# Block 14's routing ahead of the first tile table, early marks, and the second transposes in one group

## The edit

Five things change. The marks are issued at the start of the kernel instead of ahead of the first add. In the last block's turn VectorE computes block 14's gates and places ahead of the table of the first tiles (the places came behind the last attention add before), and TensorE counts block 14's choices behind the first output projection instead of behind the second. VectorE's step for the lower half of the second attention product stands in the middle of the table. In the turns of blocks 1 to 14 all four second transposes stand in one group, the first two in the PSUM banks of the attention product; the projections 4 and 5 follow in one group, then the logits. ScalarE's copy of projection 5 stands ahead of its copies of chunks 2 and 3.

```diff
+    pv_banks = [pv[:, OCT // 2 * i:OCT // 2 * (i + 1)].rearrange("p t c w -> p (t c w)") for i in range(2)]
+
+    def t2_bank(r, c):
+        if isinstance(r, int) and r >= NB - 2:
+            return gp[:, 0 if r == NB - 1 else c % 2, :]
+        return pv_banks[c] if c < 2 else gp[:, c % 2, :]
...
# ScalarE
-            bank = 0 if known(r) and r == NB - 1 else c % 2
-            nc.scalar.copy(xT2[:, c % 2].rearrange("p t r -> p (t r)"), gp[:, bank, :]).then_inc(xT2_done, 1)
+            nc.scalar.copy(xT2[:, c % 2].rearrange("p t r -> p (t r)"), t2_bank(r, c)).then_inc(xT2_done, 1)
...
             exponentials(b, 1)
+            if projects:
+                evacuate(p, 5)
             if routes:
                 keep_chunk(r, 2)
                 keep_chunk(r, 3)
-            if projects:
-                evacuate(p, 5)
             upper_a(b, 0)
...
# GpSimd, at the start
         pool.memset(kdi[:, :, :, :], 0.0).then_inc(k_zero, 1)
+        pool.wait_ge(id_in, 16)
+        for r in range(Y_RING):
+            pool.dma_start(marks[r:r + 1, :], ident[0:1, 0:NE]).then_inc(mem.tile_added[r], 16)
...
# VectorE, final_iteration
             count_early()
+            choose(r)
+            add_bias(b, 1)
+            find_places(r)
             chain = count_tiles(0)
+            lower_a(b, 1)
             list_experts(0, chain)
             list_ids(0, chain)
             list_places(0, chain)
-            lower_a(b, 1)
-            add_bias(b, 1)
-            choose(r)
+            lower_expert(0)
             add(b, 1, 0)
-            lower_expert(0)
 
         def add_last():
 
             add(NB - 1, 1, 1)
-            find_places(NB - 2)
...
# TensorE, times_v
+            if u == 0 and not (known(b) and (b == 0 or b == NB - 1)):
+                pe.wait_ge(xT2_done, (b - 1) * C + 2)
...
# TensorE, transpose2
+            elif not (known(r) and r == NB - 2):
+                if c == 0:
+                    pe.wait_ge(a_lo, (r + 1) * NU)
+                    pe.wait_ge(xT_lo, (r + 2) * C + C)
...
-                    gp[:, 0 if last else c % 2, t * P:(t + 1) * P], xn2[:, t, c * P:(c + 1) * P], ident[:, :])
+                    t2_bank(r, c)[:, t * P:(t + 1) * P], xn2[:, t, c * P:(c + 1) * P], ident[:, :])
...
# TensorE, the last block's turn
                 project_out(b, 0)
+                count_chosen(r)
                 times_v(b, 1)
                 project_out(b, 1)
-                count_chosen(r)
...
# TensorE, the other turns
             if routes:
-                transpose2(r, 0)
-                transpose2(r, 1)
+                for c in range(C):
+                    transpose2(r, c)
             if projects:
-                project(p, 4, 5)
+                project(p, 4, 6)
             if routes:
                 logits(b, r, 0)
                 logits(b, r, 1)
-                transpose2(r, 2)
-                transpose2(r, 3)
-            if projects:
-                project(p, 5, 6)
             if attends:
                 times_v(b, 0)
...
# GpSimd, ahead of the tiles
-        for r in range(Y_RING):
-            pool.dma_start(marks[r:r + 1, :], ident[0:1, 0:NE]).then_inc(added[r], 16)
         for r in range(Y_RING):
             pool.wait_ge(added[r], 16)
```

More of the change, by code:

```diff
@@ L65 @@
 LOWERED_BEHIND = (8, 10, 26, 28, 30, 32)
+AHEAD_OF_TILES = 2
 CAP = TOK + P
@@ L255, in __init__, with mixing_stage @@
         self.step = sb("step", [P, NE])
-def mixing_stage(nc, block, sem, sb, mem, x, wqkvT, bqkv, woT, bo, wg, we, identity, consts, first, late, qkv, xs, out):
+def mixing_stage(nc, block, sem, sb, mem, x, wqkvT, bqkv, woT, bo, wg, we, identity, consts, first, late, qkv, xs, marks, out):
     OUTS = 3 * C
@@ L1433, in mixing_stage, with experts_stage @@
                 op_ready=op_ready, x1_out=x1_out, listed=listed, padded=padded)
-def experts_stage(nc, block, sem, sb, mem, mixed, xs, marks, out):
+def experts_stage(nc, block, sem, sb, mem, mixed, xs, out):
     xin, both, weight, xT, yout, ident = mem.ex_x, mem.both, mem.weight, mem.ex_xT, mem.ex_y, mem.ident
@@ L1452, in experts_stage @@
     y_done = sem("x_y_done")
-    added = [sem(f"x_added{r}") for r in range(Y_RING)]
+    added = mem.tile_added
     carried = sem("x_carried")
@@ L1684, in sb @@
                 return stage.enter_context(nc.sbuf_tensor(f"s_{name}", shape, dt))
-            mixed = mixing_stage(nc, block, sem, sb, mem, x, wqkvT, bqkv, woT, bo, wg, we, identity, consts, first, late, qkv, xs, out)
-            experts_stage(nc, block, sem, sb, mem, mixed, xs, marks, out)
+            mem.tile_added = [sem(f"tile_added{r}") for r in range(Y_RING)]
+            mixed = mixing_stage(nc, block, sem, sb, mem, x, wqkvT, bqkv, woT, bo, wg, we, identity, consts, first, late, qkv, xs, marks, out)
+            experts_stage(nc, block, sem, sb, mem, mixed, xs, out)
 def kernel(**inputs):
```

## The computation

```python
x = L0_attn_x                                  # (4, 2048, 512) f32
x = x + attn(layernorm(x))                     # 16 heads of width 32
x = x + ffn(layernorm(x))

def attn(x):
    Q, K, V = proj(Wq, bq), proj(Wk, bk), proj(Wv, bv)      # each (n, h, s, d)
    scores = einsum('nqhd,nkhd->nhqk', Q, K) * scale
    out = einsum('nhql,nlhd->nqhd', softmax(scores), V)
    return einsum('nse,fe->nsf', out.reshape(n, s, e), Wo) + bo

def ffn(x):
    gate = softmax(einsum('btd,de->bte', x, Wg))             # 8 experts
    top_val, top_idx = top_k(gate, 2)
    top_w = top_val / (sum(top_val) + 1e-9)
    x_sel = take_along_axis(einsum('btd,edm->btem', x, We), top_idx[..., None], axis=2)
    return sum(x_sel * top_w[..., None], axis=2)
```

## Where the time went without the edit

| | us |
|---|---|
| median of 3 runs | 1424.67 (1423.23 to 1426.84) |
| the profiled execution | 1423.18 |
| its span in the trace | 1421.4 |
| TensorE matmuls busy | 1366.9 (96%) |
| VectorE busy | 891.1 (63%) |
| ScalarE busy | 556.1 (39%) |
| GpSimd busy | 478.3 (34%) |
| TensorE's share of the chain that ended last | 94% |

### Profiler output for the unedited kernel

One profiled execution on the slowest core, in us unless ns is written; L12 is line 12 of the kernel. 1 busy time (PEld: TensorE's weight loads), 2 busy tenths in 40 slices (PEclk: granted clock), 3 DMA queues, 4 the chain that ended last, 5 costly groups with the idle time before them and its releaser, 6 DMA issues.

```text
span 1421.4 us, 31190 instructions
## 1 busy us (share of the span) xinstructions
PE 1366.9 (96%) x10480; PEld 1119.1 (79%) x10481; DVE 891.1 (63%) x2237; ACT 556.1 (39%) x967; POOL 478.3 (34%) x338
## 2 busy tenths in 40 slices
PE   6999999999999999999999999875999999999996
PEld 5888888888888888888888888664788888888885
DVE  5458566676676765866767667584787555555553
ACT  4436355364454553635545436331222111111110
POOL 3012232223322323223122232214475544444543
PEclk9999999999999999999999999978999999999998
DMA  6865767768678667576775765848999888888885
GB/s 223 224 167 171 231 192 214 212 187 264 205 215 246 179 221 204 171 241 194 206 222 151 236 205 147 246 129 258 194 254 198 162 171 162 170 166 156 171 166 81
DMA packets 208026, 277.62 MB, mean 195 GB/s; under 512 B 16417, under 2 KB 115105, under 8 KB 205089
## 3 DMA queue, kind: packets, MB, share of 16 engines
q1 hardware_dynamic: 178096, 206.52, 50.7%
q0 software_dynamic: 29808, 69.49, 22.6%
HBM read 133.01 MB, written 142.93 MB: 194 GB/s over the span
## 4 chain that ended last, share of the span: by engine, by line
PE 94%; issue 3%; DVE 1%; ACT 1%; POOL 1%; DMA 0%; POOLq 0%
PE p_pr L1258 36%; PE p_sc L1651 18%; PE p_gp L1308 12%; PE p_pr L1651 9%; PE p_sc L1274 4%; PE p_pv L1292 4%; PE p_pv L1630 3%; PE p_gp L1240 3%; PE p_gp L1326 2%; PE p_pr L1630 1%; PE p_sc L1344 1%; POOL xs_scratch L732 1%; PE p_sc L1308 1%; DMA s_xin<-x 0%; ACT s_diag L583 0%
## 5 line engine op out<-in xcount | busy, mean ns | idle before, releaser
L1258 PE MATMUL p_pr<-s_xT,s_w_split 128*128 128x512 f32 x2304 | 547.9, 394 | 1.0 <-ACT s_outs L559 1.0
L1258 PEld LDWEIGHTS p_pr<-s_xT,s_w_split 128*128 128x128 f32 x2304 | 427.4, 188 | 94.5 <-issue 6.1
L1529 POOL DMA_INDIRECT out<-s_ex_y,s_row_of x135 | 212.9, 1577 | 211.8 <-issue 128.3
L1651 PE MATMUL p_sc<-s_w_hi,s_ex_xT 128*128 x720 | 248.1, 406 | 18.1 <-DVE s_ex_xT L1573 18.1
L714 POOL TENSOR_TENSOR s_wts<-s_wts,s_total 128x1024 f32<-128x1024 f32 x32 | 75.6, 2364 | 426.2 <-DVE s_total L811 426.2
L732 POOL DMA_INDIRECT xs_scratch<-s_xn,s_slot x128 | 129.0, 1008 | 215.1 <-DVE s_slot L945 173.9
L1308 PE MATMUL p_gp<-s_wo,s_a_split 128*128 128x512 f32 x744 | 176.3, 393 | 2.5 <-DVE s_a_split L834 2.5
L1651 PEld LDWEIGHTS p_sc<-s_w_hi,s_ex_xT 128*128 128x128 f32 x720 | 136.5, 190 | 45.5 <-issue 18.6
L1308 PEld LDWEIGHTS p_gp<-s_wo,s_a_split 128*128 128x128 f32 x744 | 141.4, 190 | 32.6 <-DVE s_a_split L834 2.9
L1651 PE MATMUL p_sc<-s_w_lo,s_ex_xT 128*128 x360 | 141.5, 393 | 0.0
L1550 ACT CAST s_ex_xT<-p_pv 128x512 fp32r<-128x512 f32 x90 | 52.8, 588 | 220.6 <-PE p_pv L1630 220.6
(11 more groups left out here) (181 smaller groups left out, 1757.0 us busy)
## 6 DMA issues: line engine op xcount, KB each, us to landing
s_ex_x<-xs_scratch SPq DMA_DIRECT2D x135, 260.0 KB, 3.1
s_xin<-x SPq DMA_DIRECT2D x16, 1024.0 KB, 5.5
q_scratch<-s_outs SPq DMA_DIRECT2D x64, 256.0 KB, 6.1
s_q<-q_scratch SPq DMA_DIRECT2D x64, 256.0 KB, 4.3
k_scratch<-s_outs SPq DMA_DIRECT2D x64, 256.0 KB, 4.4
s_kdi<-k_scratch SPq DMA_DIRECT2D x64, 256.0 KB
v_scratch<-s_outs SPq DMA_DIRECT2D x64, 256.0 KB, 3.3
s_v<-v_scratch SPq DMA_DIRECT2D x64, 256.0 KB, 4.4
```

The source lines that it names most:

```text
L1258: mm = pe.matmul(pr[:, o % 2, :], w_split[:, sp_, w, c, f:f + P], xT[:, mp, c, :], start=(n == 0), stop=(n == 3 * C - 1))
L1529: pool.indirect_dma_start(out, bass.IndirectOffsetOnAxis(row_of[:, r:r + 1].bitcast(U32), 0), yout[:, r % Y_RING, :], None, compute_op=ALU ...
L1651: mm = pe.matmul(fo[r % PR_RING], xT[:, r % PR_RING, s_, c, :], w.rearrange("p e m -> p (e m)"), start=(k == 0), stop=(k == 3 * C - 1))
```

## Measured

Run time went down by 1.4%.

| | before | after |
|---|---|---|
| median | 1423.95 us | 1403.98 us |
| ratio to before, 95% interval | | 0.9863 (0.985 to 0.9875) |
| the profiled execution, its span | 1423.18, 1421.4 us | 1403.33, 1401.5 us |
| TensorE matmuls busy | 1366.9 us | 1360.1 us |

The kernel became 20 us faster. The timeline of the kernel after, GpSimd and TensorE, at the place of the earlier trace rows: the dispatch's first and last scatter, the first two adds, and the eighth and ninth tile.

What follows compares the result with a forecast made beforehand. TensorE was taken to bound the blocks, with next to no idle time, and full rings to stall it before the expert tiles. 17.1 - 2.4 + 3.6 = 18.3 us gained gives 1406.4, predicted as 1406.5 us, range 1401 to 1413.

Steps and rivals of the forecast that it cites:

- main term: Ahead of the matmul at 994.92, between blocks and expert tiles: TensorE's 17.08 us stall should go, -17.1 us.
- early marks and early dispatch remove the stall: Block 14's dispatch begins near 943, is issued by 961, ahead of the first finished tile; the stall goes, -17.1 us.
- the later table costs 2.4 us: First tiles' table, ended near 942.8, waits 8 us for gates, count and places; 2.4 us of that on the path.
- the turns give 3.6 us: In each of 14 blocks, two projections of 12 matmuls become one of 24, saving 0.26 us, in all 3.6 us.
- The way to slower: Crowded DMA queues keep the stall, table adds 2.4 us, logits wait half a microsecond 14 times: 1430 us; slower chance 0.03.

## Afterwards

### Why the prediction was right in its main term, and where its other terms were off

It forecast 1406.5 us, a gain of 18.3 us: 17.1 for a stall that goes, less 2.4 for a later tile table, plus 3.6 from the turns. Measured were 1403.98 us against 1423.95, a gain of 20.0 us.

**Main cause.** Before, TensorE stood still for 17.08 us ahead of the eighth expert tile, because the ring of four finished tiles was full and GpSimd's adds to the output came behind its dispatch of block 14, which began only at 958.03. Two lines of the kernel before show the way from the dispatch to TensorE, the first add and VectorE's step for the fifth finished tile:

```profile
987.89 1.67 POOL L1529 DMA_INDIRECT out<-s_ex_y,s_row_of  x1 [9.78 <-issue]
...
993.04 0.75 DVE L1587 TENSOR_SCALAR s_ex_y<-p_sc,s_weight 128x512 f32<-128x512 f32 x1 [20.41 <-issue]
```

The profile names nothing for either wait. By the code GpSimd waited there for its four marks, and VectorE for a buffer of the ring that an add had freed; TensorE went on at 994.92, released by VectorE. With block 14's gates, count and places ahead of the table the dispatch begins at 936.15 (5.1 us of the lead come from the shorter turns), the adds follow the finished tiles, and the stall is gone. With that part of the change alone the kernel took 1409.12 us against 1424.13, 15.0 us of the 20.

**Step: early marks and early dispatch remove the stall. Right, but not by equal parts.** The dispatch was forecast to begin near 943 and began at 942.01 with the early routing alone. With the early marks alone 9.13 us of the stall stayed and the kernel took 1414.86 us. With the early dispatch alone none stayed, though the marks, issued at 956.42, stood behind the scatters as before: the first add waited for its tile, which was finished some 0.3 us after the last mark had landed. So the early marks were worth up to 9 us while the dispatch was late, and beside the early dispatch nothing of them is seen: the gains of the early routing alone (15.0 us) and of the turns alone (6.8 us, interval 4 to 9) already make up the 20.

The marks are 32 bytes each, and yet took 7.0 to 8.4 us to land behind the dispatch before, and 5.1 to 5.4 us with the early dispatch alone. The Trainium skill (DMA: Bandwidth & Descriptors, Queues, rings and completion order) says that a DMA's semaphore increment lands only after every earlier write of the same DMA engine, across its queues. The landing times do not contradict it, but they do not show that the scatters are what the marks waited for: at the start of the kernel, ahead of every scatter, the same marks took 5.3 to 5.7 us with the early marks alone and 5.8 to 9.1 us with the whole change.

**Step: the later table costs 2.4 us. Close to the net that was measured, but by luck: two terms partly cancel.** The forecast had the table end near 942.8 and wait 8 us more, which is 950.8, still ahead of TensorE's transposes at 952.66; the 2.4 us do not come out of these times. The first tile's matmuls lost 1.99 us of their lead and the next two tiles 0.57 us. In that sum stands a gain that the change does not explain: the first output projection of the last turn took 5.74 us at a granted clock of 1.00 and had taken 8.27 at 0.67, behind the same 2.46 us of idle time. In the three traces with the late dispatch this projection took 8.27 to 8.41 us, in the three with the early one 5.74 to 7.36; why is not shown. With the early routing alone it took 7.34 us, and the same stretch up to the third tile was 4.7 us longer than before, not 2.6. Without the shorter projection the price is therefore nearer 5 us, an estimate (2.6 and 2.5 us with the whole change): the table ends 6.0 us later against the last turn's start, the transposes wait for their loads (1.40 and 1.74 us), and VectorE's lower half of the second attention product comes 1.05 us later for TensorE.

**Step: the turns give 3.6 us. Too small; 5.1 us.** It compared only the projections (0.26 us for two groups of 12 against one of 24). A cut between small and wide matmuls also lengthens the small groups beside it (16 logits 0.57 us from start to start against 0.47). A turn shrank from 57.57 to 57.20 us, 0.37 us, and with the two projections cut apart again by two logits it was 57.67 us, though the transposes stayed together in the other PSUM banks; that kernel took 1410.88 us, in its one run.

**Not in the sum: what follows the stall.** The tile behind the stall had run at a mean granted clock of 0.61 and took 6.2 us against 3.6 now: 2.6 us more gained. It took 6.0 and 6.4 us in the two other kernels that keep a stall (the turns alone, the early marks alone), and 3.6 us in every kernel without one. And the four tiles that follow took 18.5 us against 16.2: 2.4 us lost. In the first three of them TensorE is idle for 1.5 us, 0.8 us of it in two waits for tile rows that are still being loaded, with the DMA engines at 312 GB/s against 249. That loads which had gone through while TensorE stood now fall beside the tiles is a reading, and no run tests it. It is not a fixed price of a removed stall: the same four tiles took 17.2 us with the early routing alone and 16.1 us with the whole change but projections 4 and 5 apart, both without a stall. There TensorE came to them later, 70.5 and 71.9 us behind the last turn's second scores against 68.4, which fits tiles that wait the longer for their loads the earlier they are reached. The 2.6 and 2.4 us cancelled to 0.2 us by luck.

**The way to slower** asked for adds that still land too late, and for logits that wait for ScalarE's copies. The eighth tile had no wait, and no turn of blocks 1 to 14 shows an idle time ahead of the logits.

### What to carry to other kernels

When a ring of results is full, look at what stands ahead of its consumer on the issuing engine, and at what that work itself waits for: the place to mend was some thirty small VectorE steps and one count on TensorE, several steps away from the stall. A removed stall also takes away the slow clock behind it (2.6 us here), and it can take away time in which loads caught up (between nothing and 2.4 us here); both belong in the sum, with opposite signs. Where an engine has no idle time, the order of its work can still be worth something: put small matmuls side by side, and price a cut by the start-to-start times of the groups on both sides of it.

### What the runs showed of the hardware that was not expected

- In this kernel one more cut between 512-column projections and small matmuls cost 0.47 us of TensorE's time in every turn, with no idle time in any record; it is seen only in the starts.
- The same 24 matmuls behind the same idle time took 5.74, 7.34 and 8.27 us in three traces, at granted clocks of 1.00, 0.76 and 0.67. In each of these, the 64 small matmuls ahead had taken 3.64 us, behind 4.4 us of idle time, and the level rose during or ahead of the projection. So about 2.5 us of a difference of this kind can lie in when the granted clock rises.
- Between the first and the second scatter of block 14's dispatch GpSimd stood for 7.10 us before and 3.65 us after, with nothing that the profile names ("issue"), while the others follow within 0.3 us. Block 13's dispatch, in both kernels, has 0.30 us there too. What GpSimd did in block 14's stays open; the early dispatch got shorter by it, from 18.0 to 14.4 us.
